# Layer-norm moments for two rounds at once in a fused graph-network pass

### Which function is being tuned?

```python
def _layernorm(x, axis=-1, eps=1e-05):
    m = jnp.mean(x, axis=axis, keepdims=True)
    v = jnp.var(x, axis=axis, keepdims=True)
    return (x - m) / jnp.sqrt(v + eps)
...
    h = jnp.maximum(_layernorm(x, axis=-1), 0.0)
    # third layer, h in place of x inside:
    msgs = edge_weight[:, None] * h[src]
    agg = jax.ops.segment_sum(msgs, dst, num_segments=N)
    x = x + agg @ W.T + b
    # fourth layer: h = relu(layernorm(x)) again, scaled by 1/sqrt(degree)
```

### What does the change do?

The chain of small operations runs once for two rounds, on 128x12 views of two neighbouring slots (`if s % 2 == 0: return`), and the buffers of the chain have four slots. The two additions on GpSimd become one, into `halves`. The root runs two rounds behind the measure and not three, the reciprocal, factor and shift three behind and not four; ScalarE's relu handles two rounds' edges in one call, four rounds behind the later of them; `into_rows` handles two rounds' nodes in one call. The order of the stages in a round is changed on VectorE and ScalarE. The number of relu, bn_stats, select, gather and matmul instructions is the same.

```diff
@@ -1785,14 +1785,13 @@
-    stage, plain, plain_t = sb("stage", [P, 8, B, W]), sb("plain", [P, 2, B, D]), sb("plain_t", [P, 2, B, D])
+    stage, plain, plain_t = sb("stage", [P, 8, B, W]), sb("plain", [P, 4, B, D]), sb("plain_t", [P, 2, B, D])
...
-    gap, square, inner, var = (sb(n, [P, 2, rows]) for n in ("gap", "square", "inner", "var"))
-    both, rstd = sb("both", [P, 8, rows]), sb("rstd", [P, 4, rows])
-    std, ones_inv, factor, shift = sb("std", [P, 2, rows]), sb("ones_inv", [P, 8, rows]), sb("factor", [P, 4, rows]), sb("shift", [P, 4, rows])
+    gap, square, var, std, rstd, factor, shift = (sb(n, [P, 4, rows]) for n in ("gap", "square", "var", "std", "rstd", "factor", "shift"))
+    halves, ones_inv = sb("halves", [P, 8, rows, 2]), sb("ones_inv", [P, 8, rows])
...
@@ -1806,6 +1805,16 @@
     def has_nodes(n):
...
+    def two(tile, s, slots=4):
+        return tile[:, s % slots - 1:s % slots + 1, :]
+
+    def two_stats(s):
+        return stats[:, s % 4 - 1:s % 4 + 1, :, :].rearrange("p s n f -> p (s n) f")
+
+    def two_halves(s, h):
+        return halves[:, s - 1:s + 1, :, h]
+
+    assert NORMS % 2 == 0 and BEHIND % 2 == 0
...
@@ -1837,14 +1846,13 @@
             def add_halves(n, s):
-
+                if s % 2 == 0:
+                    return
...
-                if known(n, 2):
-                    pool.wait_ge(s_var, n - 1)
...
-                p.tensor_tensor(inner[:, s % 2, :], stats[:, s % 4, :, 2], stats[:, s % 4, :, 5], ALU.add)
-                p.tensor_tensor(both[:, s, :], stats[:, s % 4, :, 1], stats[:, s % 4, :, 4], ALU.add).then_inc(s_both, 1)
+                p.tensor_tensor(halves[:, s - 1:s + 1, :, :].rearrange("p s n h -> p (s n) h"),
+                                two_stats(s)[:, :, 1:3], two_stats(s)[:, :, 4:6], ALU.add).then_inc(s_both, 2)
...
@@ -1870,25 +1878,33 @@
             def subtract_halves(n, s):
+                if s % 2 == 0:
+                    return
...
-                if known(n, 2):
-                    dve.wait_ge(s_square, n - 1)
-                v.tensor_tensor(gap[:, s % 2, :], stats[:, s % 4, :, 1], stats[:, s % 4, :, 4], ALU.subtract).then_inc(s_gap, 1)
+                if known(n, 4):
+                    dve.wait_ge(s_square, n - 3)
+                v.tensor_tensor(two(gap, s).rearrange("p s n -> p (s n)"), two_stats(s)[:, :, 1], two_stats(s)[:, :, 4], ALU.subtract).then_inc(s_gap, 2)
...
             def variance(n, s):
+                if s % 2 == 0:
+                    return
...
-                if known(n, 2):
-                    dve.wait_ge(s_std, n - 1)
-                v.tensor_tensor(var[:, s % 2, :], square[:, s % 2, :], inner[:, s % 2, :], ALU.add).then_inc(s_var, 1)
+                if known(n, 4):
+                    dve.wait_ge(s_std, n - 3)
+                v.tensor_tensor(two(var, s), two(square, s), two_halves(s, 1), ALU.add).then_inc(s_var, 2)
...
             def invert(n, s):
+                if s % 2 == 0:
+                    return
...
-                v.reciprocal(rstd[:, s % 4, :], std[:, s % 2, :]).then_inc(s_rstd, 1)
+                v.reciprocal(two(rstd, s), two(std, s)).then_inc(s_rstd, 2)
...
             def scale(n, s):
+                if s % 2 == 0:
+                    return
...
@@ -1896,11 +1912,13 @@
-                v.tensor_tensor(factor[:, s % 4, :], rstd[:, s % 4, :], ones_inv[:, s, :], ALU.mult).then_inc(s_factor, 1)
+                v.tensor_tensor(two(factor, s), two(rstd, s), two(ones_inv, s, 8), ALU.mult).then_inc(s_factor, 2)
...
             def offset(n, s):
+                if s % 2 == 0:
+                    return
...
-                v.scalar_tensor_tensor(shift[:, s % 4, :], both[:, s, :], -0.5, factor[:, s % 4, :], ALU.mult, ALU.mult).then_inc(s_shift, 1)
+                v.scalar_tensor_tensor(two(shift, s), two_halves(s, 0), -0.5, two(factor, s), ALU.mult, ALU.mult).then_inc(s_shift, 2)
...
             def choose(i, s):
...
@@ -1917,8 +1935,8 @@
-            rounds.run(dve, ((4, invert, NORMS), (1, subtract_halves, NORMS), (2, variance, NORMS), (NODE + L - 1, choose, STEPS),
-                             (4, scale, NORMS), (0, measure, NORMS), (4, offset, NORMS), (NODE + L + 1, finish, STEPS)))
+            rounds.run(dve, ((2, variance, NORMS), (1, subtract_halves, NORMS), (NODE + L - 1, choose, STEPS), (3, invert, NORMS),
+                             (0, measure, NORMS), (3, scale, NORMS), (NODE + L + 1, finish, STEPS), (3, offset, NORMS)))
...
@@ -1926,29 +1944,39 @@
             def root(n, s):
+                if s % 2 == 0:
+                    return
...
-                if known(n, 2):
-                    act.wait_ge(s_rstd, n - 1)
-                sc.activation(std[:, s % 2, :], var[:, s % 2, :], ACT.Sqrt, bias=k.eps[:, 0:1], scale=1.0 / D).then_inc(s_std, 1)
+                if known(n, 4):
+                    act.wait_ge(s_rstd, n - 3)
+                sc.activation(two(std, s), two(var, s), ACT.Sqrt, bias=k.eps[:, 0:1], scale=1.0 / D).then_inc(s_std, 2)
...
             def square_gap(n, s):
+                if s % 2 == 0:
+                    return
...
-                if known(n, 2):
-                    act.wait_ge(s_var, n - 1)
-                sc.activation(square[:, s % 2, :], gap[:, s % 2, :], ACT.Square, scale=D ** 0.5 / 2).then_inc(s_square, 1)
+                if known(n, 4):
+                    act.wait_ge(s_var, n - 3)
+                sc.activation(two(square, s), two(gap, s), ACT.Square, scale=D ** 0.5 / 2).then_inc(s_square, 2)
...
             def into_rows(i, s):
+                if s % 2 == 0:
+                    return
...
-                sc.activation(y[:, s, :, AUX + 1], factor[:, (s + BEHIND) % 4, B:rows], ACT.Copy)
-                sc.activation(y[:, s, :, AUX + 2], shift[:, (s + BEHIND) % 4, B:rows], ACT.Copy).then_inc(s_aux, 1)
+                for o in (s - 1, s):
+                    sc.activation(y[:, o, :, AUX + 1], factor[:, (o + BEHIND) % 4, B:rows], ACT.Copy)
+                    sc.activation(y[:, o, :, AUX + 2], shift[:, (o + BEHIND) % 4, B:rows], ACT.Copy).then_inc(s_aux, 1)
...
             def relu(e, s):
+                if s % 2 == 0:
+                    return
...
-                if known(e, 2):
-                    act.wait_ge(s_eturned, e - 1)
-                for q in range(B):
-                    made = sc.activation(plain[:, s % 2, q, :], stage[:, s, q, 0:D], ACT.Relu, bias=shift[:, s % 4, q:q + 1], scale=factor[:, s % 4, q:q + 1])
-                made.then_inc(s_relu, 1)
+                if known(e, 4):
+                    act.wait_ge(s_eturned, e - 3)
+                for o in (s - 1, s):
+                    for q in range(B):
+                        made = sc.activation(plain[:, o % 4, q, :], stage[:, o, q, 0:D], ACT.Relu, bias=shift[:, o % 4, q:q + 1], scale=factor[:, o % 4, q:q + 1])
+                    made.then_inc(s_relu, 1)
...
             def evacuate(e, s):
...
@@ -1972,8 +2000,8 @@
-            rounds.run(act, ((EDGE + 9, into_ring, STEPS), (EDGE + 7, evacuate, STEPS), (EDGE + 5, relu, STEPS),
-                             (3, root, NORMS), (1, square_gap, NORMS), (NODE + L + 1, inverse_root, STEPS), (NODE + L + 6, into_rows, STEPS)))
+            rounds.run(act, ((EDGE + 4, relu, STEPS), (2, root, NORMS), (1, square_gap, NORMS), (EDGE + 9, into_ring, STEPS), (EDGE + 7, evacuate, STEPS),
+                             (NODE + L + 1, inverse_root, STEPS), (NODE + L + 5, into_rows, STEPS)))
...
@@ -1985,7 +2013,7 @@
-                    last = t.transpose(bank(k.ps_b, s)[:, q, :], plain[:, s % 2, q, :], k.ident[:, :])
+                    last = t.transpose(bank(k.ps_b, s)[:, q, :], plain[:, s % 4, q, :], k.ident[:, :])
...
             def weigh(e, s):
```

### What does the profiler show before the change?

How to read it: one execution, slowest core, us unless ns; L and a number is a source line. 1 busy time by engine, 2 the same in 40 slices (tenths; PEclk the granted TensorE clock), 3 DMA queues, 4 the chain that set the end, 5 groups by cost and what they waited for, 6 DMA issues and landing times. The chain is left out here.

```text
span 4521.3 us, 128491 instructions
## 1 busy us (share of the span) xinstructions
PE 4052.4 (90%) x29274; PEld 3465.3 (77%) x29275; DVE 3640.2 (81%) x12371; ACT 3193.8 (71%) x9463; POOL 3171.5 (70%) x3412
## 2 busy tenths in 40 slices
PE   5999999799999969888898869999689999789998
PEld 3999999799999957666666646666467777668886
DVE  7999999466666648777777758999689999868887
ACT  3999999443444337777677649999667777578886
POOL 5677775477777738888888865444588888477774
PEclk7999999899999979999999879999799999989999
DMA  3777777598999846655665659999768888779997
GB/s 117 246 245 245 246 246 239 164 272 258 270 275 265 260 125 97 94 94 93 93 95 94 93 78 293 303 299 300 199 148 205 207 206 207 187 206 249 250 249 190
DMA packets 1528949, 904.42 MB, mean 200 GB/s; under 512 B 142412, under 2 KB 1472367, under 8 KB 1528791
## 3 DMA queue, kind: packets, MB, share of 16 engines
q1 hardware_dynamic: 1409623, 745.99, 59.2%
q0 software_dynamic: 119168, 156.70, 20.1%
HBM read 550.85 MB, written 351.47 MB: 200 GB/s over the span
## 5 line engine op out<-in xcount | busy, mean ns | idle before, releaser
L1330 DVE TENSOR_TENSOR select<-lane,place 128x1024 f32<-128x1024 f32 x784 | 954.0, 1217 | 18.9 <-PEq L118 14.4
L540 POOL DMA_INDIRECT sums<-summed,sidx x392 | 631.8, 1612 | 127.4 <-issue 119.1
L1403 POOL DMA_INDIRECT stage<-x,src_col x376 | 429.5, 1142 | 197.9 <-ACT h L1503 137.8
L1836 POOL DMA_INDIRECT stage<-table,src_col x392 | 476.2, 1215 | 101.3 <-issue 101.1
L2056 POOL DMA_INDIRECT stage<-table,src_col x392 | 404.7, 1032 | 130.8 <-issue 129.5
L1673 POOL DMA_INDIRECT stage<-table,src_col x392 | 388.9, 992 | 152.7 <-issue 148.7
L1562 PE MATMUL ps_c<-ring,select 128*128 x3136 | 479.1, 275 | 0.0
L1771 PE MATMUL ps_c<-ring,select 128*128 x3136 | 478.3, 275 | 0.0
L849 POOL TENSOR_TENSOR x<-x,bias 128x512 f32<-128x512 f32 x196 | 256.3, 1307 | 284.6 <-POOLq L58 284.6
L2120 PEld LDWEIGHTS ps_c<-ring,select 128*128 128x128 f32 x3136 | 382.3, 192 | 94.3 <-issue 94.3
L1727 ACT ACTIVATE ring<-ps_sum,share_col 128x128 f32 (+1 forms) x392 | 122.6, 364 | 432.8 <-PE ps_sum L1757 427.8
(11 more groups left out here) (252 smaller groups left out, 11682.9 us busy)
## 6 DMA issues: line engine op xcount, KB each, us to landing
table<-y SPq DMA_DIRECT2D x390, 264.0 KB
node_x<-table SPq DMA_DIRECT2D x390, 264.0 KB, 4.0
table<-y SPq DMA_DIRECT2D x390, 256.0 KB, 3.2
sums<-zeros SPq DMA_DIRECT2D x195, 264.0 KB
agg<-sums SPq DMA_DIRECT2D x195, 264.0 KB
node_x<-x SPq DMA_DIRECT2D x195, 256.0 KB, 2.9
node_x<-table SPq DMA_DIRECT2D x195, 256.0 KB
res<-x SPq DMA_DIRECT2D x195, 256.0 KB
```

Of the source, the lines that this page charges most:

```text
L540: pool.indirect_dma_start(out=sums, out_offset=bass.IndirectOffsetOnAxis(ap=sidx[:, s, q:q + 1], axis=0), in_=summed[:, s, q, :], in_offse ...
L1330: return v.tensor_tensor(select[:, slot, :, :], k.lane[:, :].unsqueeze(1).to_broadcast([P, T * B, P]), k.place[:, bass.ds(i * T * B, T * B ...
L1403: pool.indirect_dma_start(out=stage[:, s, q, :], out_offset=None, in_=table, in_offset=bass.IndirectOffsetOnAxis(ap=k.src_col[:, e * B + q ...
L1836: pool.indirect_dma_start(out=stage[:, s, q, :], out_offset=None, in_=table, in_offset=bass.IndirectOffsetOnAxis(ap=k.src_col[:, e * B + q ...
```

### How fast was the old version?

| what | value |
|---|---|
| median of 3 runs | 4540.15 us (4529.39 to 4541.65) |
| the profiled execution's own time | 4522.98 us |
| its span | 4521.3 us |
| TensorE (PE) busy | 4052.4 us, 90% |
| VectorE (DVE) busy | 3640.2 us, 81% |
| ScalarE (ACT) busy | 3193.8 us, 71% |
| GpSimd (POOL) busy | 3171.5 us, 70% |
| select written by VectorE, four passes (L1330) | 954.0 us, mean 1217 ns |
| gather of `linear_pass` (L1836, POOL) | 476.2 us, mean 1215 ns |

### What was expected?

VectorE, busy all the time, was taken to bound the linear pass at 3.26 us a round. Halving five small operations saves 0.19 us, less 0.03 for width: 0.16 us a round, about 32 us; 4540 - 32 = 4508 us, between 4496 and 4528.

### What happened to the run time?

The edit saved 1.1% of the run time.

The kernel after took 4486.21 us (median of 4 runs, 4475.36 to 4496.69) beside 4538.24 us for the kernel before (median of 4 runs, 4529.39 to 4541.65); the ratio is 0.9889, with a 95% interval of 0.987 to 0.9908. That is 52 us less, where 32 us had been forecast. The profiled executions have spans of 4473.4 and 4521.3 us, 47.9 us apart.

What follows compares the result with a forecast made beforehand.

Steps and rivals of the forecast that it cites:

- The direction: Whole kernel: faster by over 0.3% with chance 0.82, within 0.3% with 0.14.
- VectorE limits the pass: Linear pass: VectorE is busy for all of 100 us, in which it runs 399 instructions, 13 a round.
- The term for the steady round: VectorE's five small operations in the linear pass: 0.38 us a round halved to 0.19 us, leaving 0.16 us saved after widening.
- 0.03 us taken back by the doubled width: VectorE's small operations on doubled width: an estimated 0.03 us a round given back, their cost looking fixed, not by element.
- forecast 3.10 us: Linear pass: a round falls from 3.26 to 3.10 us, still above TensorE's 3.01 us and the DMA's 2.90 us.
- over 196 rounds and the few of the drain: Whole linear pass: 0.16 us saved in each of 196 rounds and a few of the drain, about 32 us.
- The feared loss: Linear pass, ScalarE's bursts: VectorE loses 0.5 us per pair of rounds, round grows 0.09 us, kernel about 4558 us; called unlikely.
- the 4% chance for slower: Whole kernel: chance of 0.04 that the change makes it slower by over 0.3%.

### Why was the prediction wrong in size?

The direction and the limit were right; the size was not. The prediction said 4508 us, 32 us less, between 4496 and 4528; measured were 4486 us, 52 us less.

- The main cause of the measured outcome is that VectorE, which limits the pass, runs fewer small operations: the chain that makes factor and shift runs once for two rounds (in pairs). The steady round fell from 3.28 to 3.10 us, and the last 180 rounds took 31.7 us less (580.5 to 548.9 us). The new order and lags without the pairs left most steady rounds at 3.31 us, the 180 rounds at 590.6 us and the kernel at a ratio of 1.001, so the order did not make the steady round shorter.
- VectorE limits the pass: right. A spare operation of 128x6 added to each round of the changed kernel raised the round from 3.10 to 3.17 us and the pass by 14.6 us.
- The term for the steady round was 0.16 us: five small operations at 0.38 us a round by the distances between their starts, half of that saved, and 0.03 us taken back by the doubled width. The small operations gave about that: their distances fell from 0.76 to 0.45 us for two rounds, 0.15 or 0.16 us a round, of which the taking back is 0.03 to 0.04 us. But the round fell by 0.18 us, since the two bn_stats of the edges, which the change does not touch, cost 0.37 us on average in place of 0.40 us. The sum had no term for that. That the new round came out at the forecast 3.10 us is luck in part: it had been reckoned from 3.26 us, a count of instructions in a window, where the distance between starts is 3.28 us. Over 180 rounds the missing 0.02 us are 3 us.
- On that small cost the Trainium skill, page "VectorE: DVE Perf Modes", section "The TRN2 errata", gives 58 cycles and one per element at 0.96 GHz from SBUF to SBUF; worked out from it, an estimate is 67 ns at 6 elements and 73 ns at 12. The trace agrees in part: 0.07 us for shift at either width and 0.07 us for the spare operation, but the distances of the others go from 0.04 to 0.10 us at 6 elements and from 0.07 to 0.13 us at 12, while their records last 0.12 to 0.25 us.
- The step that failed is "over 196 rounds and the few of the drain": it priced the whole pass by a steady round. The first 32 rounds, which lie ahead of the stretch from 3350 to 3900 us that had been read, had other limits in the kernel before. They gave 15.8 us, where 0.16 us a round would have given 5 us. In the rounds with edges alone, most of the first 17, VectorE waited 1.88 us a round for GpSimd's additions, behind two gathers; a round there took 2.76 us and takes 2.58 us with one addition for two rounds (the stretch up to the first addition into y: 49.6 to 44.9 us). With the two additions made one but nothing done in pairs it took 2.62 us. In the next 15 rounds the kernel before took 3.8 us each, because a gather began 0.05 us after select (VectorE's writing of the 0/1 matrices), took 2.01 us in place of 0.96 us, and held back the addition that releases the variance and the next select. The changed kernel runs these in 47.1 us, not 58.1. Of these 11.1 us, 15 x 0.18 = 2.7 us are the shorter round, and about 8.4 us, an estimate by subtraction, the lock that is gone. With the order and lags alone the 15 rounds took 50.9 us: they end the lock, without any pair.
- These 47.4 us are what the two traces show for the pass, which has 212 rounds and not the 200 of the sum. The medians differ by 52 us; the remaining 5 us lie within the scatter of the runs (4475 to 4497 us after) and have no cause in the trace. The parts of the two traces before and behind the pass, which were not changed, differ by 5 us each, one up and one down.
- The feared loss, bursts on ScalarE that make VectorE wait, did not come in the changed kernel: VectorE's rows in the steady rounds carry no idle time. It was nearer than the 4% chance for slower made it look: the same pairs with the old order and lags took 4626 us, ratio 1.0198, since GpSimd then waited 3.09 us for a relu and VectorE 1.44 us for GpSimd. That chain runs through GpSimd's gathers, which the prediction did not follow. So neither part of the change gives the gain alone: order and lags without pairs cost the last 180 rounds 10.1 us, pairs without them 94.2 us, and both together save 31.7 us.

### What carries over to other kernels?

Price a small operation on a saturated engine by the distance between starts, not by its duration, and price each stretch of a pass by its own limit: look at the first rounds as well as at the steady ones. Work done once for two rounds holds buffers longer, so count back from each buffer's reader to the transfer that waits for it, and shorten the lags with the pairing. Where one engine's instruction holds up another's and the two also release each other, a tenth or two of a microsecond in their phase can decide between rounds of 3.3 and 3.8 us: a gather that began 0.05 us after select kept 15 rounds long, and one that began 0.12 us ahead of it ended that. So a reordering is judged by a trace and not by its count of instructions.

### What did the runs show of the hardware?

Both kinds of GpSimd instruction seen here, the gather's issue and the small addition, are held until select ends when they begin during it (select: VectorE, 128x1024, both inputs in SBUF). The gather's issue took 0.95 to 0.97 us alone, 1.46 or 1.47 us when it started 0.60 us into select, 1.61 us when 0.47 us, and 2.01 us when 0.05 us into it; each time it ended 0.84 to 0.87 us after select. An addition of 128x6 took 1.19 us in place of 0.21 us when its record began 0.08 us into select, and 1.29 us when it began 0.02 us ahead of select; it ended 0.05 us after select both times. A gather that began 0.12 us ahead of select took 0.97 us. VectorE itself lost nothing: from select to the next start were 1.13 or 1.14 us in all these cases, except where the next instruction waited for the held addition.

The Trainium skill, page "SBUF — State Buffer", section "Who interferes with whom", says that a VectorE instruction with two SBUF inputs contends with a GpSimd instruction that reads SBUF, and that whichever is issued second blocks until the first is done. The addition that began 0.08 us into select agrees: it ended 0.05 us after select. The same section has a `tensor_tensor` that does not stall a DMA issued from GpSimd, and infers that this one takes only the read side. Here the gather's issue was held by a `tensor_tensor`, by up to 1.05 us, so for the gather the measurement decides. This gather reads its row numbers from SBUF; whether that reading is what was held, no run here shows.
